# Two layer norms from one pass of statistics, their rows made by ScalarE, and routing steps moved up in the order of heads

## The chip, the cores and the metric

The kernel runs on one core of one Trainium2 chip. The metric is the device time of one execution in microseconds (us). The engines are TensorE (PE in the profile; PEld is its weight load), VectorE (DVE), ScalarE (ACT), GpSimd (POOL) and SyncE (SP), which issues the transfers. Each runs its own queue in order, and they wait for each other on semaphores.

## What is computed

x has 512 rows of 1024. Three residual blocks follow each other: cross-attention over 8192 rows of context (and x itself), block-local and global self-attention with 16 heads of 64, and a routed feed-forward. All three see a layer-normed x, and the third norms its input once more:

```python
x = x + xattn(layernorm(x), ctx, ctx, wq, wk, wv, wo)
x = x + attn(layernorm(x), Wq, bq, Wk, bk, Wv, bv)
x = x + ffn(layernorm(x), ln_gamma, ln_beta, spline_bases, spline_slopes, output_scale)

def ffn(x, ...):
    mu, var = mean(x), mean((x - mu) ** 2)
    xf = (x - mu) * rsqrt(var + 1e-5) * ln_gamma + ln_beta
    cluster_scores = sign(xf) @ cluster_sigs.T      # 8 clusters of 8 tiles
    tile_scores = sign(xf) @ tile_sigs.T            # 64 tiles of 16 columns
    tile_idx = argmax(tile_scores within the best cluster)
    x_slice = xf[:, the 16 columns of that tile]
    # min and max of x_slice over the rows of each tile, a spline in 16 pieces
    return x + delta placed in those 16 columns
```

The x in the last line is the once-normed row, so the kernel's output row is the residual plus the once-normed residual (the base) plus delta.

## The kernel before

The rows lie in four tiles of 128 (`NT`), one row per partition. Projections and cross-attention come first; self-attention is the last long stage. It runs over 64 heads of a tile, u = 16 i + h: tile i from 0 to 3, head h from 0 to 15. In each head

- TensorE makes the scores (L1984 and what follows; L1994 adds a mask for which GpSimd has written a flag, L527), then the transposes of the probabilities of head u-2 (L2017), then the value products of head u-3 (L2033);
- VectorE takes the rows' maximum (L1414) and makes a bias of it (L1418);
- ScalarE copies the transposes of head u-2 out of PSUM (L856, there is one bank for them, so the next head's transposes wait for this copy), then takes the Exp of head u (L848).

Beside the heads of tile i, the engines route tile i-1. VectorE's share is cut into steps of `route(i, step)`, and two tables, `beside` (for tile i-1) and `beside_later` (for tile i-2), say behind which head's bias each step stands. `heads_over` and `heads_add` (L1428, L1436) divide eight heads' outputs by their sums and add them to the residual `xres`. Steps 0 and 1 are the statistics of `xres` (half by half) and the variance; 2 normalises into `xln`; 3 is the statistics of `xln`; 4 normalises that into `xff`. GpSimd makes each power var^-0.5 (L465, `rsqrt`), of which VectorE refines a root (L920 to L923), adds `xln` to `xres` (`base`, L544), and multiplies `xff` by gamma and adds beta (`affine`, L536 and L538). ScalarE takes the sign of `xff` (L860). Steps 6 and 7 of VectorE are the product with the tiles' signs (L1487) and its sums (L1489), 8 and 9 the best cluster and the one-hot tile (L1493 to L1508), 10 and 11 the selection of the 16 columns (L1512, L1514), 12 the row's minimum and maximum (L1517 to L1524). TensorE transposes those (`mm_turn`, three matmuls, L2047 to L2049), ahead of head 6 of the tile after next, and `extremes` (L1531 to L1533) reads them.

```python
            beside = {6: (1,), 7: (2,), 8: (3,), 9: (4,), 14: (6,), 15: (7,)}
            beside_later = {0: (8, 9), 1: (10,), 2: (11,), 3: (12,)}
```

After the last head comes the tail. The end of tile 2's routing and all of tile 3's run on VectorE, step 5 taking the place of GpSimd's `affine` (L1464 and L1470), then the splines, and stores and a scatter end the program. The order of each engine's work is the order in which this code is written; nothing else sorts it.

## Time and profile before

| | us |
|---|---|
| median of 3 executions | 1253.59 (1253.23 to 1255.48) |
| the profiled execution | 1255.42 |
| its span, first to last instruction | 1253.5 |
| TensorE busy | 1203.0 (96%) |
| VectorE busy | 780.1 (62%) |
| ScalarE busy | 492.3 (39%) |
| GpSimd busy | 99.1 (8%) |

The profiled execution's own time lies 1.9 us over its span. Busy times are sums over the whole program: they don't tell which engine a stage waits for. For that one reads the chain of waits and the timelines of a stage.

### The profile page before, as it was taken

The numbers are of one execution on the slowest core, as the hardware profiler recorded it, in microseconds if no ns is written. First come the engines' busy times: TensorE is split into PE (matmuls) and PEld (weight loads), VectorE is DVE, ScalarE is ACT, GpSimd is POOL, SyncE is SP. The second block draws the span as 40 slices with busy tenths as digits, with TensorE's granted clock in tenths as the row PEclk, the third lists the DMA queues.
The fourth block names the chain that finished last, engine by engine and source line by source line (L and its number), as shares of the span: only waits on it lengthen the run. The fifth ranks groups of instructions, "written<-read, shape, count | busy, mean of one in ns | idle before, by whom it ended". The sixth has DMA issues, their size and how long they took to land.

```text
span 1253.5 us, 14759 instructions
## 1 busy us (share of the span) xinstructions
PE 1203.0 (96%) x5874; PEld 1002.1 (80%) x5874; DVE 780.1 (62%) x1068; ACT 492.3 (39%) x710; POOL 99.1 (8%) x149
## 2 busy tenths in 40 slices
PE   5999999999999999999999999999999999999963
PEld 4888888778888888888888888888778888789961
DVE  5332358875766746748657567444454437789997
ACT  4331334453432533443435325412233225566641
POOL 3000000000000000000000000000010012315541
PEclk8999999999999999999999999999999999999985
DMA  5222022232042141330421422341313100100001
GB/s 206 79 92 98 1 101 73 95 134 101 35 168 101 60 142 67 105 132 34 168 94 39 151 87 72 130 157 43 153 68 134 68 34 34 34 1 18 19 1 34
DMA packets 16580, 105.44 MB, mean 84 GB/s; under 512 B 2432, under 2 KB 2560, under 8 KB 4736
## 3 DMA queue, kind: packets, MB, share of 16 engines
q1 hardware_dynamic: 16224, 104.48, 23.0%
q8 instruction: 47, 0.77, 0.2%
q0 software_dynamic: 288, 0.02, 0.1%
q14 instruction: 21, 0.17, 0.0%
HBM read 102.38 MB, written 2.11 MB: 83 GB/s over the span
## 4 chain that ended last, share of the span: by engine, by line
PE 89%; DVE 6%; POOL 2%; ACT 1%; issue 1%; DMA 0%; POOLq 0%; DVEq 0%; ACTq 0%
PE psum L1643 53%; PE psum L1787 23%; PE psum L2033 3%; PE psum L1740 2%; PE psum L2017 2%; PE psum L1984 1%; PE psum L1994 1%; PE psum L1989 1%; PE psum L1653 1%; DVE hmax L1414 1%; PE psum L1997 1%; PE psum L1944 1%; PE psum L1678 0%; DVE stat L903 0%; POOL slot L509 0%
## 5 line engine op out<-in xcount | busy, mean ns | idle before, releaser
L1643 PE MATMUL psum<-slot,xT 128*128 128x512 f32 x1776 | 450.4, 391 | 0.9 <-issue 0.9
L1643 PEld LDWEIGHTS psum<-slot,xT 128*128 128x128 f32 x1776 | 332.4, 188 | 69.5 <-issue 1.3
L1643 PE MATMUL psum<-xT,slot 128*128 128x512 f32 x744 | 172.3, 391 | 0.6 <-POOL slot L509 0.6
L1787 PE MATMUL psum<-slot,qT 128*128 128x512 f32 x680 | 163.7, 392 | 2.3 <-DVE slot L1073 1.3
L1643 PEld LDWEIGHTS psum<-xT,slot 128*128 128x128 f32 x744 | 138.8, 188 | 30.0 <-POOL slot L509 1.0
L1787 PEld LDWEIGHTS psum<-slot,qT 128*128 128x128 f32 x680 | 126.4, 188 | 29.0 <-issue 3.3
L1787 PE MATMUL psum<-slot,qs 128*128 128x512 f32 x504 | 118.4, 389 | 0.0
L664 ACT CAST slot<-slot_raw 128x2048 fp32r<-128x2048 f32 x39 | 74.8, 1919 | 100.4 <-PE psum L1643 55.9
L1787 PEld LDWEIGHTS psum<-slot,qs 128*128 128x128 f32 x504 | 94.5, 188 | 19.6
L1643 PE MATMUL psum<-xslot,xT 128*128 128x512 f32 x240 | 93.5, 389 | 0.0
L1073 DVE TENSOR_TENSOR slot<-slot_raw,slot 128x2048 fp32r<-128x2048 f32 x39 | 89.0, 2287 | 4.8 <-ACT slot L664 3.6
L1151 DVE SCALAR_TENSOR_TENSOR oacc<-oacc,alpha_o,psum 128x512 f32<-128x512 f32 x64 | 47.5, 745 | 61.7 <-PE psum L1643 61.5
L465 POOL TENSOR_TENSOR rs<-var,power 128x1 f32<-128x1 f32 x16 | 8.8, 553 | 957.5 <-DVE var L909 956.7
L897 DVE TENSOR_TENSOR slot<-raw,slot 128x2048 fp32r<-128x2048 f32 x25 | 57.1, 2290 | 42.3 <-ACT slot L577 42.3
L640 ACT CAST xT<-psum 128x512 fp32r<-128x512 f32 x68 | 36.8, 594 | 107.3 <-PE psum L1740 107.3
L577 ACT CAST slot<-raw 128x2048 fp32r<-128x2048 f32 x27 | 51.6, 1915 | 66.0 <-PE psum L1643 60.4
L1643 PE MATMUL psum<-slot,qT 128*128 128x512 f32 x288 | 67.1, 391 | 1.5 <-DVE qT L935 1.5
L707 ACT ACTIVATE sp<-sp,nbias 128x512 f32<-128x512 f32 x48 | 34.2, 713 | 84.5 <-DVE adiff L1129 84.5
L1079 DVE TENSOR_TENSOR slot<-slot_raw,slot 128x2048 fp32r<-128x2048 f32 x17 | 38.8, 2286 | 43.3 <-ACT slot L684 43.3
L2033 PE MATMUL psum<-oacc,prob 128*128 128x64 f32 x512 | 64.1, 269 | 0.0
L1643 PEld LDWEIGHTS psum<-slot,qT 128*128 128x128 f32 x288 | 53.6, 188 | 12.6 <-issue 1.7
L2033 PEld LDWEIGHTS psum<-oacc,prob 128*128 128x128 f32 x512 | 62.2, 192 | 0.0
(236 smaller groups left out, 1444.1 us busy)
## 6 DMA issues: line engine op xcount, KB each, us to landing
slot_raw<-in_keys_dram SPq DMA_DIRECT2D x25, 1024.0 KB, 4.8
slot_raw<-in_values_dram SPq DMA_DIRECT2D x17, 1024.0 KB, 4.8
xslot_raw<-in_values_dram SPq DMA_DIRECT2D x15, 1024.0 KB, 4.8
xslot_raw<-in_keys_dram SPq DMA_DIRECT2D x7, 1024.0 KB, 4.8
xres<-in_x_dram SPq DMA_DIRECT2D x8, 512.0 KB, 4.5
raw<-in_wq_dram SPq DMA_DIRECT2D x4, 1024.0 KB, 6.5
raw<-in_wk_dram SPq DMA_DIRECT2D x4, 1024.0 KB, 4.8
raw<-in_wv_dram SPq DMA_DIRECT2D x4, 1024.0 KB, 4.8
```

The costliest lines, as they stand in the source:

```text
L577: nc.scalar.copy(dst, raw[:, par, :]).then_inc(piece_hi, 1)
L640: nc.scalar.copy(pT[:, 0, kt, :], psum[:, bank, :]).then_inc(t_hi, 1)
L664: nc.scalar.copy(lo_buf(k_buf(g, K_HI[f])), raw_buf(k_buf(g, K_LO[f]))).then_inc(k_hi[f], 1)
L707: nc.scalar.activation(at, psum[:, X_BANK + m, :] if pair and not half else at, ACT.Exp, bias=nbias[:, q:q + 1], scale=-X_SCALE if half el ...
L897: V.tensor_tensor(dst, raw[:, par, :], hi.bitcast(F32), ALU.subtract).then_inc(piece_lo, 1)
L1073: V.tensor_tensor(lo_buf(k_buf(g, K_LO[f])), k_raw(g, f), lo_buf(k_buf(g, K_HI[f])).bitcast(F32), ALU.subtract).then_inc(k_lo[f], 1)
L1079: V.tensor_tensor(lo_buf(lo[u]), raw_buf(lo[u]), lo_buf(hi[u]).bitcast(F32), ALU.subtract).then_inc(v_lo[u], 1)
L1151: V.scalar_tensor_tensor(out=o, in0=o, scalar=alpha_o[:, q:q + 1], in1=psum[:, PV_BANKS[dh][q], :], op0=ALU.mult, op1=ALU.add).then_inc(o_ ...
L1643: ins = nc.tensor.matmul(dst, st(a), mov(c), start=first and n == 0, stop=last and n == 2, skip_group_check=shared)
L1740: ins = nc.tensor.transpose(psum[:, bank, q * P:(q + 1) * P], sp[:, q, kt * P:(kt + 1) * P], ident[:])
L1787: ins = nc.tensor.matmul(psum[:, bank0 + m, :], q_part(f, a, c, m), half_rows(k_buf(g, (K_LO if b else K_HI)[f]), c), start=first and b == ...
L2033: ins = nc.tensor.matmul(psum[:, 4 + 2 * (i % 2) + h // 8, (h % 8) * HD:(h % 8 + 1) * HD], hpT[:, u % 2, kt * P:(kt + 1) * P], val[:, kt, ...
```

## The change

Of a row with mean m and variance v, the once-normed row is (x - m) r with r = (v + eps)^-0.5. Its mean is zero and its variance v / (v + eps), so the second norm's factor is, together with the first, (x - m) r' with r' = (v + eps v + eps (1 + eps))^-0.5. The new kernel makes both variances in step 1 from one set of statistics, one power of two columns on GpSimd (`rsqrt_pair`), and one root of two columns in step 2, with two small operations for bias and factors (`shifts`). Steps 3 and 4 and `xln` are gone. ScalarE makes the two rows: `twice_normed` writes `xff`, and `base` writes r x + x - r m over `xres`, which GpSimd and VectorE did before.

Steps stand elsewhere: `heads_over` of the second half in head 3 (4 before), `heads_add` of it in head 4 (5), steps 0, 1 and 2 in heads 4 to 6, the sign in head 12 (13), steps 6 to 12 from head 12 on (14), `heads_add` of the first half in head 14 (12). In the tail all of tile 2's steps now come ahead of tile 3's last outputs.

```diff
@@ memory and GpSimd
-        power = sb("power", [P, 1])
+        power = sb("power", [P, 2])
-        xln = late[:, 1, 0:D]
-        over = xln[:, 0:HALF]
+        over = late[:, 1, 0:HALF]
+            def rsqrt_pair(i):
+                n = 2 * (i % 2)
+                pool.wait_ge(ln_var, 2 * NT + i + 1)
+                nc.gpsimd.tensor_tensor(rs0[:, n:n + 2], var[:, n:n + 2], power[:], ALU.pow).then_inc(ln_pow, 1)
+                pool.wait_ge(ln_pow, 2 * NT + i + 1)
-            def base(i):
-                pool.wait_ge(xln_ready, i + 1)
-                nc.gpsimd.tensor_tensor(xres[:, i, :], xres[:, i, :], xln, ALU.add).then_inc(base_ready, 1)
-                pool.wait_ge(base_ready, i + 1)
...
-                        if h == 6:
-                            rsqrt(2 * NT + 2 * (i - 1), 2 * ((i - 1) % 2))
-                        if h == 7:
-                            base(i - 1)
+                        if h == 5:
+                            rsqrt_pair(i - 1)
                         if h == 8:
-                            rsqrt(2 * NT + 2 * (i - 1) + 1, 2 * ((i - 1) % 2) + 1)
-                        if h == 9:
                             affine(i - 1)
-            rsqrt(4 * NT - 2, 2 * ((NT - 1) % 2))
-            base(NT - 1)
-            rsqrt(4 * NT - 1, 2 * ((NT - 1) % 2) + 1)
+            rsqrt_pair(NT - 1)
@@ ScalarE
+            def twice_normed(i):
+                n = 2 * (i % 2) + 1
+                act.wait_ge(shifts_ready, i + 1)
+                if i >= 1:
+                    act.wait_ge(mm_ready, i)
+                nc.scalar.activation(xff, xres[:, i, :], ACT.Identity, bias=rsq[:, n, 0:1],
+                                     scale=rsq[:, n, 2:3]).then_inc(xff_ready, 1)
+            def base(i):
+                n = 2 * (i % 2)
+                act.wait_ge(shifts_ready, i + 1)
+                nc.scalar.activation(xres[:, i, :], xres[:, i, :], ACT.Identity, bias=rsq[:, n, 0:1],
+                                     scale=rsq[:, n, 1:2]).then_inc(base_ready, 1)
...
-                if u >= HEADS and u < NU and u % HEADS == 13:
+                if u >= HEADS and u < NU and u % HEADS == 12:
                     sign(u // HEADS - 1)
...
+                if u >= HEADS and u % HEADS == 7 and u < NU:
+                    twice_normed(u // HEADS - 1)
+                if u >= HEADS and u % HEADS == 8 and u < NU:
+                    base(u // HEADS - 1)
...
+            base(NT - 1)
             place_last()
@@ VectorE, heads_over
-                if hf == 0 and i >= 1:
-                    dve.wait_ge(base_ready, i)
@@ VectorE
+            def shifts(i):
+                n = 2 * (i % 2)
+                V.tensor_scalar(rsq[:, n:n + 2, 0], rsq[:, n:n + 2, 2], mv[:, n, 0:1], -1.0, ALU.mult, ALU.mult)
+                V.tensor_scalar(rsq[:, n, 1:2], rsq[:, n, 2:3], 1.0, None, ALU.add).then_inc(shifts_ready, 1)
@@ VectorE, route
                     half_stats(xres[:, i, :], n, 1)
-                    variance(n)
+                    dve.wait_ge(dve_step, chain.n)
+                    chain.link(V.bn_aggr(mv[:, n, :], stat[:, n].rearrange("p g s -> p (g s)")))
+                    chain.link(V.tensor_scalar(var[:, n:n + 1], mv[:, n, 1:2], EPS, None, ALU.add))
+                    V.scalar_tensor_tensor(out=var[:, n + 1:n + 2], in0=var[:, n:n + 1], scalar=EPS,
+                                           in1=mv[:, n, 1:2], op0=ALU.mult, op1=ALU.add).then_inc(ln_var, 1)
                 elif step == 2:
-                    normalise(xres[:, i, :], xln, k, n, xln_ready)
-                elif step == 3:
-                    dve.wait_ge(xln_ready, i + 1)
-                    stats(xln, n + 1)
-                elif step == 4:
-                    normalise(xln, xff, k + 1, n + 1, xff_ready)
+                    dve.wait_ge(ln_pow, 2 * NT + i + 1)
+                    a, b, c = (rsq[:, n:n + 2, m] for m in range(3))
+                    chain.link(V.tensor_tensor(a, rs0[:, n:n + 2], rs0[:, n:n + 2], ALU.mult))
+                    chain.link(V.tensor_tensor(a, a, var[:, n:n + 2], ALU.mult))
+                    chain.link(V.tensor_scalar(b, a, -0.5, 1.5, ALU.mult, ALU.add))
+                    chain.link(V.tensor_tensor(c, b, rs0[:, n:n + 2], ALU.mult))
+                    if i < NT - 1:
+                        shifts(i)
                 elif step == 5:
                     dve.wait_ge(affine_full, 32)
-                    c = root(k + 1, n + 1)
...
-                        V.scalar_tensor_tensor(out=xff[:, cols], in0=xln[:, cols], scalar=mv[:, n + 1, 0:1],
+                        V.scalar_tensor_tensor(out=xff[:, cols], in0=xres[:, i, cols], scalar=mv[:, n, 0:1],
                                                in1=gam[:, cols], op0=ALU.subtract, op1=ALU.mult).then_inc(dve_step, 1)
...
+                    shifts(i)
@@ VectorE, the table and the tail
-            beside = {6: (1,), 7: (2,), 8: (3,), 9: (4,), 14: (6,), 15: (7,)}
-            beside_later = {0: (8, 9), 1: (10,), 2: (11,), 3: (12,)}
+            beside = {5: (1,), 6: (2,), 12: (6,), 13: (7,), 14: (8,), 15: (9,)}
+            beside_later = {0: (10,), 1: (11,), 2: (12,)}
...
-                if h == 12:
+                if h == 14:
                     heads_add(i, 0)
-                if h == 13:
+                if u == NU - 1:
                     route(i, 0)
                 if i >= 1:
+                    if h == 3:
+                        heads_over(i - 1, 1)
                     if h == 4:
-                        heads_over(i - 1, 1)
-                    if h == 5:
                         heads_add(i - 1, 1)
+                        route(i - 1, 0)
...
-            for step in (8, 9, 10):
+            for step in (10, 11, 12):
                 route(NT - 2, step)
             heads_over(NT - 1, 1)
             heads_add(NT - 1, 1)
-            for tile, step in ((-1, 1), (-2, 11), (-1, 2), (-1, 3), (-2, 12), (-1, 5)):
-                route(NT + tile, step)
+            route(NT - 1, 1)
             extremes(NT - 2)
+            route(NT - 1, 2)
+            route(NT - 1, 5)
```

On ScalarE, heads 7 to 12 of tile 3, the old queue has only the sign between the Exps and copies (here heads 12 and 13):

```order
L848 ACTIVATE prob,hsum<-psum,hbias 128x512
L856 COPY prob<-psum 128x512
L848 ACTIVATE spare,hsum<-psum,hbias 128x512
L860 ACTIVATE slot<-late 128x1024
L856 COPY prob<-psum 128x512
```

The new queue, from the Exp of head 7 (the row of `spare`) on:

```order
L842 ACTIVATE spare,hsum<-psum,hbias 128x512
L858 ACTIVATE late<-xres,rsq 128x1024
L850 COPY prob<-psum 128x512
L842 ACTIVATE prob,hsum<-psum,hbias 128x512
L865 ACTIVATE xres<-xres,rsq 128x1024
L850 COPY prob<-psum 128x512
```

Two passes over 1024 columns stand between the Exps of heads 7 and 9 and the copies behind them.

On VectorE, in the tail before, from the last row maximum's bias on (`tsc`, `csc`: scores of tiles and clusters; `xs`: the selected columns; `late`: xff and xln):

```order
L1418 TENSOR_SCALAR hbias<-hmax 128x1
L1489 TENSOR_REDUCE tsc<-slot 128x64
L1493 TENSOR_REDUCE csc<-tsc 128x8
L1495 SCALAR_TENSOR_TENSOR csc<-csc,steps 128x8
L1497 TENSOR_REDUCE small<-csc 128x1
L1498 TENSOR_SCALAR csc<-csc,small 128x8
```

and further down, behind the last outputs:

```order
L1514 TENSOR_REDUCE xs<-late 128x16
L920 SCALAR_TENSOR_TENSOR rsq<-rs,var 128x1
L922 TENSOR_SCALAR rsq<-rsq 128x1
L923 TENSOR_TENSOR rsq<-rsq,rs 128x1
L929 TENSOR_SCALAR late<-xres,mv,rsq 128x1024
L903 BN_STATS stat<-late 128x6 x2
L908 BN_AGGR mv<-stat 128x2
L909 TENSOR_SCALAR var<-mv 128x1
```

The same place in the new kernel, from the second variance of tile 3 on (`tmm`: tile 2's extremes):

```order
L1469 SCALAR_TENSOR_TENSOR var<-var,mv 128x1
L1555 TENSOR_REDUCE tmm<-psum 64x1
L1556 TENSOR_REDUCE tmm<-psum 64x1
L1557 CAST slot<-psum 64x128
L1475 TENSOR_TENSOR rsq<-rs 128x2
L1476 TENSOR_TENSOR rsq<-rsq,var 128x2
L1477 TENSOR_SCALAR rsq<-rsq 128x2
L1478 TENSOR_TENSOR rsq<-rsq,rs 128x2
L1487 SCALAR_TENSOR_TENSOR late<-xres,mv,late 128x512 x2
```

The second normalising pass and the second statistics are gone, and tile 2's extremes stand between the variance and the root.

## Rows read from the trace of the kernel before

**Rows 1.** The page's part 4: shares of the chain that ended last, by engine.

```profile
PE 89%; DVE 6%; POOL 2%; ACT 1%; issue 1%; DMA 0%; POOLq 0%; DVEq 0%; ACTq 0%
```

**Rows 2.** Timeline, TensorE, heads stage: start us, us, engine, line, operation, wait before.

```profile
1111.14 0.48 PE L1984 MATMUL psum<-slot,qT 128*128 128x512 f32 x1
...
1151.30 0.47 PE L1984 MATMUL psum<-slot,qT 128*128 128x512 f32 x1
...
1151.99 0.66 PE L2017 MATMUL psum<-ident,prob 128*128 128x128 f32 x4
...
1153.29 0.48 PE L1984 MATMUL psum<-slot,qT 128*128 128x512 f32 x1
...
1154.30 0.63 PE L2017 MATMUL psum<-ident,prob 128*128 128x128 f32 x4 [0.15 <-ACT prob L856]
...
1155.85 0.47 PE L1984 MATMUL psum<-slot,qT 128*128 128x512 f32 x1
...
1176.04 0.47 PE L1984 MATMUL psum<-slot,qT 128*128 128x512 f32 x1
...
1177.98 0.48 PE L1984 MATMUL psum<-slot,qT 128*128 128x512 f32 x1
...
1206.70 0.47 PE L1984 MATMUL psum<-slot,qT 128*128 128x512 f32 x1
```

**Rows 3.** Timeline of ScalarE: before the value projection, then in the heads stage.

```profile
932.64 1.24 ACT L592 ACTIVATE oacc<-xres,rsq 128x1024 f32<-128x1024 f32 x1 [0.76 <-POOL rsq L480]
933.79 0.56 ACT L586 CAST xT<-psum 128x512 fp32r<-128x512 f32 x1
...
1113.01 0.70 ACT L848 ACTIVATE prob<-psum,hbias 128x512 f32<-128x512 f32 x1
...
1138.40 1.06 ACT L860 ACTIVATE slot<-late 128x1024 fp32r<-128x1024 f32 x1 [0.67 <-POOL late L538]
...
1152.90 0.69 ACT L848 ACTIVATE prob<-psum,hbias 128x512 f32<-128x512 f32 x1 [1.48 <-DVE hbias L1418]
...
1153.58 0.58 ACT L856 COPY prob<-psum 128x512 f32<-128x512 f32 x1
```

**Rows 4.** Timeline of VectorE from the last row maximum to the tail's middle.

```profile
1207.72 0.69 DVE L1414 TENSOR_REDUCE hmax<-psum 128x1 f32<-128x512 f32 x1
...
1208.52 1.21 DVE L1489 TENSOR_REDUCE tsc<-slot 128x64 f32<-128x1024 f32 x1
...
1210.67 0.22 DVE L1502 SCALAR_TENSOR_TENSOR tsc<-tsc,steps 128x64 f32<-128x64 f32 x1
...
1212.99 0.20 DVE L1424 RECIPROCAL hinv<-hsum 128x8 f32<-128x8 f32 x1
...
1215.72 1.85 DVE L1514 TENSOR_REDUCE xs<-late 128x16 f32<-128x1024 f32 x1
1217.61 0.22 DVE L920 SCALAR_TENSOR_TENSOR rsq<-rs,var 128x1 f32<-128x1 f32 x1
...
1218.24 0.81 DVE L929 TENSOR_SCALAR late<-xres,mv,rsq 128x1024 f32<-128x1024 f32 x1
...
1220.88 0.72 DVE L1521 TENSOR_SCALAR tsc<-slot 128x64 f32<-128x64 f32 x1
...
1222.27 0.22 DVE L920 SCALAR_TENSOR_TENSOR rsq<-rs,var 128x1 f32<-128x1 f32 x1 [0.16 <-POOL rs L465]
...
1225.57 0.28 DVE L1531 TENSOR_REDUCE tmm<-psum 64x1 f32<-64x128 f32 x1
...
1227.47 1.22 DVE L1489 TENSOR_REDUCE tsc<-slot 128x64 f32<-128x1024 f32 x1
```

**Rows 5.** One line's durations (min/median/max ns); then two groups of GpSimd by line.

```profile
L1436 DVE TENSOR_TENSOR xres<-xres,late x8: 681/692/2398, 1105.4 to 1214.0; 128x512 f32<-128x512 f32 x8
...
L465 POOL TENSOR_TENSOR rs<-var,power 128x1 f32<-128x1 f32 x16 | 8.8, 553 | 957.5 <-DVE var L909 956.7
...
L479 POOL TENSOR_TENSOR rsq<-rsq,rs 128x1 f32<-128x1 f32 x8 | 1.5, 191 | 0.7
```

More of the change, by code:

```diff
@@ L245, in program @@
         spread_ready, ssign_full, ssign_ready = sem("spread_ready"), sem("ssign_full"), sem("ssign_ready")
-        xln_ready, base_ready = sem("xln_ready"), sem("base_ready")
+        shifts_ready, base_ready = sem("shifts_ready"), sem("base_ready")
         xff_ready, gamma_done = sem("xff_ready"), sem("gamma_done")
@@ L464, in rsqrt @@
                 pool.wait_ge(ln_var, k + 1)
-                nc.gpsimd.tensor_tensor(rs0[:, n:n + 1], var[:, n:n + 1], power[:], ALU.pow).then_inc(ln_pow, 1)
+                nc.gpsimd.tensor_tensor(rs0[:, n:n + 1], var[:, n:n + 1], power[:, 0:1], ALU.pow).then_inc(ln_pow, 1)
                 pool.wait_ge(ln_pow, k + 1)
+            def rsqrt_pair(i):
[3 more added lines that the diff above has]
+                pool.wait_ge(ln_pow, 2 * NT + i + 1)
             def shift(k, n):
@@ L1436, in heads_add @@
                 chain.link(V.tensor_tensor(r, r, over, ALU.add))
+            def shifts(i):
+                n = 2 * (i % 2)
+                V.tensor_scalar(rsq[:, n:n + 2, 0], rsq[:, n:n + 2, 2], mv[:, n, 0:1], -1.0, ALU.mult, ALU.mult)
+                V.tensor_scalar(rsq[:, n, 1:2], rsq[:, n, 2:3], 1.0, None, ALU.add).then_inc(shifts_ready, 1)
             def route(i, step):
-                k = 2 * NT + 2 * i
                 oh = onehot[:, i, :]
@@ L1469, in route @@
                         dve.wait_ge(dve_step, done + hf + 1)
-                        V.scalar_tensor_tensor(out=xff[:, cols], in0=xff[:, cols], scalar=c, in1=bet[:, cols],
-                                               op0=ALU.mult, op1=ALU.add).then_inc(xf_ready, 1)
+                        V.scalar_tensor_tensor(out=xff[:, cols], in0=xff[:, cols], scalar=rsq[:, n + 1, 2:3],
+                                               in1=bet[:, cols], op0=ALU.mult, op1=ALU.add).then_inc(xf_ready, 1)
+                    shifts(i)
                 elif step == 6:
```

## The prediction

> **What bounds the kernel now.** First the chain of work that ended last: 89% of the span is TensorE, 6% VectorE [rows 1]. Nothing that the change touches runs before the heads stage, which begins near 1075 us, so two stretches matter: the heads and the tail behind them. In the second, VectorE's timeline has instruction on instruction from 1207.72 us on, with one wait of 0.16 us in 20 us [rows 4]: there the chain is VectorE's.
>
> In the heads stage the reader should look at where each head's scores matmul starts (L1984) [rows 2]. Undisturbed, two heads of tiles 1 and 2 are 1.99 us apart (1151.30 to 1153.29) and those of tile 3 1.94 us (1176.04 to 1177.98). Heads 16 to 48 take 64.90 us for 32 x 1.99 = 63.7 us, plus about 0.25 us for the three transposes of routing that stand ahead of head 38: 0.9 us of stalls. Heads 48 to 63 take 30.66 us for 15 x 1.94 + 0.25 = 29.35: 1.3 us of stalls. Together TensorE loses **2.2 us** there and runs at full pace otherwise. The mechanism is seen once, at head 37: its transposes (L2017) start 1.01 us after its scores instead of 0.69 us, 0.14 us after ScalarE's copy ended (1153.58 + 0.58), and that copy stood behind an Exp that had waited 1.48 us for VectorE's row maximum [rows 2, 3]. So a head's copy must end 0.55 us (0.69 less 0.14) after the next head's scores begin. ScalarE's own head is an Exp (0.68 us to the next instruction) and a copy (0.58): some 1.2 of 1.99 us.
>
> **Part 1: the tail, on VectorE.** Its start t0 is the end of the last row maximum and bias, 1208.52 [rows 4]. From there VectorE never waits for TensorE until the sign products end at 1227.47, so each instruction counts. What goes:
> - Steps 7 and 8 of tile 2, now in heads 13 and 14 of tile 3: 1208.52 to 1210.67, -2.15 us.
> - The first root, the first normalising pass, the second statistics and their variance, gone with the second norm: from 1217.61 to 0.16 us before 1220.88, -3.11 us.
> - Step 12 of tile 2 took 1.55 us, of which 0.16 us waiting for GpSimd and 0.72 in a small operation (L1521) that starts while GpSimd adds the base (L544). ScalarE makes the base now; taken at 0.2, as the small operations before 1212.99 average, L1521 loses 0.5. -0.69 us.
>
> What comes:
> - One half statistics of tile 3 moved behind the last maximum, +0.61. A second variance, +0.20. A root of four chained operations for three, +0.13.
> - The sign pass on ScalarE had the three extremes operations (0.2 us each, from 1225.57) beside it. They now stand earlier, so VectorE waits or makes the shifts there: +0.22.
> - The wait for the power. GpSimd's answer comes the power's own time and some 0.40 us after VectorE starts the variance (an estimate: 0.15 the variance, two hand-overs near the 0.14 us between copy and transposes above); the extremes cover 0.68 us of it. The power of 128x1 takes 0.55 us, the same engine's product of 128x1 0.19 [rows 5], so the power itself is 0.36. For 128x2 the trace has no row: between 0.55 (width costs nothing) and 0.91 (it is paid twice). Neither row is nearer in kind, so I take the middle, 0.73: +0.45 us (+0.27 to +0.63).
>
> Sum: -5.95 + 1.61 = **-4.34 us**, -4.5 to -4.15 with the power's bounds. The last output product is no new bound: VectorE asked for it 4.5 us after t0 (1212.99) without a wait and now asks 5.7 us after t0 (0.61 + steps 9 and 10, 2.32, + step 11, 1.89, + step 12, 0.86). Behind 1227.47 nothing changes: ScalarE's base of tile 3 (1.24 us) is wanted only some 20 us later.
>
> **Part 2: VectorE in the heads.** A maximum and its bias take 0.80 us (1207.72 to 1208.52 [rows 4]), so a head leaves VectorE 1.99 - 0.80 = 1.19 us for other work. The new order gives it in heads 12 to 1: step 6 (1.24, as step 7), 7 and 8 (2.15), an addition (0.72), 9 and 10 (2.32), 11 (1.89): 8.32 us against six times 1.19. The addition's 0.72 is the unblocked row with its hand-over; the others are distances between rows. So the maximum of head 2 is **1.2 us late**. An Exp on time starts 1.87 us after its scores (head 16: 1111.14, 1113.01 [rows 2, 3]); 1.2 late, it is done at 3.75, the copy behind it at 4.35, and the limit is 2 x 1.99 + 0.55 = 4.53: no stall. The old order gave 7.60 us of it, all but the addition, to the five heads 14 to 2 and was 1.65 us late at head 3: that is the 0.32 us at head 37 and the like in tile 3. **Gone.** The addition of the first half (L1436) took up to 2.40 us for 0.69 [rows 5], when it met GpSimd's gamma and beta; it now stands in head 14, past them, and the sign no longer waits for them in ScalarE's queue. **Gone too.** All 2.2 us of stalls have a cause that the change takes away.
>
> **Part 3: ScalarE in the heads.** The two new passes are the price. A pass of this shape is in the trace, in the norms before the projections: 1.24 us, and the next instruction 1.15 us after its start [rows 3]. They stand behind the Exp of heads 7 and 8. With S the scores of head 7 and everything on time: Exp ends S+2.55, pass S+3.70, copy S+4.28 (limit S+4.53), Exp S+4.86, second pass S+6.0, copy S+6.6; its limit is S+6.52. So about 0.1 us is lost when all is on time, and every late 0.1 us of VectorE adds nearly 0.1. VectorE is late at head 7 by about 0 (tile 1), 0.2 (tile 2, after the transposes' 0.25 us) and 0.5 us (tile 3, whose head is 0.05 us shorter), plus some 0.2 us in head 6 if the power takes 0.73. Stalls: 0.3 + 0.5 + 1.0 = **+1.8 us** (0.55: +1.1; 0.91: +2.4). The sign, one head earlier, ends S+3.6 after head 11's scores and its copy at S+4.1: hidden; with its cover gone it would cost up to 0.4 us a tile.
>
> Here the trace speaks first against the change: the pass that VectorE does from SBUF in 0.81 us [rows 4] takes ScalarE 1.24 [rows 3]. The Trainium skill ("ScalarE: Activation LUTs", Rules for kernel authors) says to use VectorE, not ScalarE, for add and multiply. By that rule six passes lose 6 x 0.43 = 2.6 us and the sum would end near 1252; the rows give the pass idle time on ScalarE instead, except for the last tenths.
>
> **Part 4: what the tail starts from.** In heads 12 to 14 of tile 3 VectorE has 4.11 us of work for 3 x 1.14: the last maximum is 0.7 us late, and t0 is 2.5 us after the last scores. Before it was 1.8 (1206.70 to 1208.52), since TensorE had been held back too: **+0.7 us**.
>
> GpSimd loses the four additions of the base and four of its powers; they were beside other work. Its flags for head 9 now wait behind the pair's power and are needed four heads later. The stores of tiles 0 and 1 start at other times with nothing behind them. Nothing.
>
> **Sum.** Stalls -2.2 + 1.8, lateness +0.7, tail -4.3: **-4.1 us**. The profiled execution took 1255.42 us for a span of 1253.5; it gives 1251.3. It lies 1.8 us over the median 1253.59, to which the prediction is held: **1249.5 us**.
>
> **Rivals.**
> - *ScalarE fits.* The power takes 0.55 and the copies keep a tenth or two. For it: VectorE idles in heads 7, 9 and 10. Against it: the limit is missed by 0.1 us even on time. Stalls 0 to 1.1: -4.8 to -6.0, 1248.2.
> - *The heads give back more.* The power takes 0.91 us or more and tile 3 loses over 1.5 us: -2.6 to -3.3, 1250.6.
> - *The change does not do what it says in the tail*: the wait for the power and for the sign take the place of what was removed, or each of the six passes costs the 0.43 us by which ScalarE is slower (1.24 against 0.81 [rows 3, 4]), 2.6 us on top. For it: both waits are on VectorE's chain, and ScalarE has a limit behind each pass. -1.0 to -2.4, 1252.
> - *Slower: ScalarE becomes the bound of the heads.* Place: the copies behind the nine passes (six new, three signs). If each holds TensorE for its full time, 6 x 1.15 + 3 x 0.96 = 9.8 us comes and 2.2 goes: 9.8 - 2.2 + 0.7 - 4.3 = +4.0, 1257.6. It decides from 0.65 us a pass on. Against it: the old sign, of 1.06 us with a wait of 0.67 ahead of it [rows 3], left all stalls of the old heads together at 2.2 us.
>
> **How the numbers follow.** Forecast 0.47, ScalarE fits 0.27, more given back 0.14, tail does not 0.09, slower 0.03. The range 1247.0 to 1251.7 holds the first two and most of the third; the runs before lie 2 us apart, so I leave it that wide. 0.2% (2.5 us) is about what a measurement of this kernel tells from no change. Below 1251.1 lie the first two and nearly all of the third: faster 0.87, same 0.10, slower 0.03.
>
> **What would show it.** Heads 2 to 4 without a stall; starts of the scores of heads 9 and 10 of a tile pushed by 0.1 to 0.5 us, each behind a copy; no L1436 above 0.7 us; heads 16 to 63 about 0.4 us shorter; the tail from the last bias to the end of the sign products 14.6 us for 18.95; the paired power near 0.7 us. It is wrong if copies behind the passes hold TensorE by over 0.7 us each, if the tail shortens by under 3.5 us, or if another engine ends the tail.

## The result and the profile after

| us | before | changed |
|---|---|---|
| median of 7 executions each | 1255.62 (1253.23 to 1255.79) | 1250.90 (1248.70 to 1251.41) |
| ratio of the times, 95% interval | | 0.9964, 0.9954 to 0.9973 |
| the profiled execution, its span | 1255.42, 1253.5 | 1251.18, 1249.4 |
| VectorE, ScalarE, GpSimd busy | 780.1, 492.3, 99.1 | 765.1, 499.9, 85.6 |

The changed kernel is 0.36% faster, some 4.5 us (3.4 to 5.8). Executions of either kernel fall on two levels about 2.3 us apart, and the profiles show the same step in the start of head 16 (1109.0 to 1109.1 us in four of the profiles below, 1110.8 to 1111.5 in the others), so the stages are timed from the scores of head 16 on.

The chain of the page after, where [rows 1] had 89% and 6%:

```profile
PE 90%; DVE 5%; ACT 2%; POOL 1%; issue 1%; DMA 0%; POOLq 0%; DVEq 0%; ACTq 0%
```

VectorE's part is smaller and ScalarE's larger. The four stages, each from a start of one row to a start of another (t0: first VectorE instruction behind the last bias; signs: the product with the signs of tile 3 is done, next is the sum over tiles), with the kernels of the experiments. Each row is one profile; the second profile of e5 gives the same stages within 0.1 us (sum 136.38), so differences of some tenths are read from here, and not from the whole times, whose intervals are over 2 us wide:

| us | heads 16 to 63 | scores of head 63 to t0 | t0 to signs | signs to end | sum |
|---|---|---|---|---|---|
| before | 95.56 | 1.82 | 18.95 | 26.03 | 142.36 |
| changed | 95.03 | 2.37 | 14.43 | 26.06 | 137.89 |
| e1, arithmetic alone | 95.43 | 1.80 | 15.61 | 26.12 | 138.96 |
| e2, moves alone | 96.27 | 2.80 | 18.60 | 26.19 | 143.86 |
| e9, moves, base on ScalarE | 96.15 | 2.48 | 17.92 | 26.14 | 142.69 |
| e4, second pass at head 10 | 94.44 | 2.68 | 14.43 | 26.08 | 137.63 |
| e5, one pass on VectorE | 93.45 | 2.38 | 14.44 | 26.21 | 136.48 |
| e3, both on VectorE | 93.68 | 2.38 | 14.55 | 26.05 | 136.66 |
| e6, a third pass | 99.66 | 2.38 | 14.43 | 26.07 | 142.54 |
| e7, addition at head 12 | 95.04 | 2.38 | 14.43 | 26.11 | 137.96 |
| e8, spread | 93.45 | 2.57 | 15.16 | 26.13 | 137.31 |
| e10, spread, old tail order | 93.45 | 2.58 | 13.39 | 26.18 | 135.60 |

The changed kernel wins 4.47 us by this sum: 4.52 in the tail, 0.53 in the heads, less 0.55 for a later t0. Between the spans it is 4.1, since head 16 began 0.37 us later in the changed kernel's profile.

The tail, VectorE's timeline of the changed kernel (the columns of [rows 4]):

```profile
1208.11 0.69 DVE L1429 TENSOR_REDUCE hmax<-psum 128x1 f32<-128x512 f32 x1
1208.84 0.15 DVE L1433 TENSOR_SCALAR hbias<-hmax 128x1 f32<-128x1 f32 x1
1208.91 0.68 DVE L918 BATCH_NORM_STATS2 stat<-xres 128x6 f32<-128x512 f32 x1
...
1214.50 0.20 DVE L1439 RECIPROCAL hinv<-hsum 128x8 f32<-128x8 f32 x1
...
1217.34 0.16 DVE L1469 SCALAR_TENSOR_TENSOR var<-var,mv 128x1 f32<-128x1 f32 x1
...
1218.38 0.16 DVE L1475 TENSOR_TENSOR rsq<-rs 128x2 f32<-128x2 f32 x1 [0.29 <-POOL rs L471]
...
1219.17 1.42 DVE L1487 SCALAR_TENSOR_TENSOR late<-xres,mv,late 128x512 f32<-128x512 f32 x2
...
1223.34 1.22 DVE L1513 TENSOR_REDUCE tsc<-slot 128x64 f32<-128x1024 f32 x1
```

One root stands where there were two [rows 4], tile 2's cluster step is gone from behind the last bias, and half the statistics has come. VectorE waits once, 0.29 us, for the paired power. Two lines' durations (min/median/max ns):

```profile
L471 POOL TENSOR_TENSOR rs<-var,power x4: 699/705/711, 1124.8 to 1217.6; 128x2 f32<-128x2 f32 x4
...
L1448 DVE TENSOR_TENSOR xres<-xres,late x8: 682/682/693, 1110.4 to 1215.5; 128x512 f32<-128x512 f32 x8
```

The paired power takes 0.705 us, and no addition meets GpSimd any more (2398 ns at most before [rows 5]).

The heads: tile 3's pair of passes, ScalarE and then TensorE of the changed kernel:

```profile
1192.69 0.69 ACT L842 ACTIVATE prob<-psum,hbias 128x512 f32<-128x512 f32 x1 [0.63 <-DVE hbias L1433]
...
1193.37 1.23 ACT L858 ACTIVATE late<-xres,rsq 128x1024 f32<-128x1024 f32 x1
1194.50 0.57 ACT L850 COPY prob<-psum 128x512 f32<-128x512 f32 x1
1194.96 0.70 ACT L842 ACTIVATE prob<-psum,hbias 128x512 f32<-128x512 f32 x1
...
1195.64 1.24 ACT L865 ACTIVATE xres<-xres,rsq 128x1024 f32<-128x1024 f32 x1
1196.77 0.58 ACT L850 COPY prob<-psum 128x512 f32<-128x512 f32 x1
```

```profile
1194.03 0.48 PE L2010 MATMUL psum<-slot,qT 128*128 128x512 f32 x1
...
1195.21 0.63 PE L2043 MATMUL psum<-ident,prob 128*128 128x128 f32 x4 [0.33 <-ACT prob L850]
1195.68 1.00 PE L2059 MATMUL psum<-oacc,prob 128*128 128x64 f32 x8
1196.49 0.48 PE L2010 MATMUL psum<-slot,qT 128*128 128x512 f32 x1
...
1198.77 0.47 PE L2010 MATMUL psum<-slot,qT 128*128 128x512 f32 x1
```

The copy ends at 1195.07, 1.04 us after head 57's scores, for a limit of 0.55. The transposes start 0.14 us later, and the next two scores come 2.46 and 2.28 us apart for 1.94. So it is in each tile: 0.23 us lost in tile 1 (in head 26, which is head 10 of the tile), 0.20 and 0.30 in tile 2 (heads 41 and 42), 0.52 and 0.34 in tile 3 (heads 57 and 58), 1.6 us together. No other head stalls, but for the 0.25 us of the three transposes.

### The profile page after: what moved, and what is told of

Same layout as the page of the kernel before. It is cut to its first block, busy times and chain, and to the rows that moved or that the text cites. A ratio compares the mean times of both kernels' runs of the same rounds, so it can differ in the third digit from the quotient of the medians.

```text
span 1249.4 us, 14726 instructions
## 1 busy us (share of the span) xinstructions
PE 1203.8 (96%) x5874; PEld 1003.3 (80%) x5874; DVE 765.1 (61%) x1049; ACT 499.9 (40%) x717; POOL 85.6 (7%) x141
## 4 chain that ended last, share of the span: by engine, by line
PE 90%; DVE 5%; ACT 2%; POOL 1%; issue 1%; DMA 0%; POOLq 0%; DVEq 0%; ACTq 0%
PE psum L1669 53%; PE psum L1813 23%; PE psum L2059 4%; PE psum L2043 2%; PE psum L1766 2%; PE psum L2010 1%; PE psum L2015 1%; PE psum L2020 1%; PE psum L1679 1%; PE psum L2023 1%; PE psum L1970 1%; PE psum L1704 0%; POOL slot L515 0%; ACT slot L571 0%; DVE xs L1538 0%
## 5 line engine op out<-in xcount | busy, mean ns | idle before, releaser
L464 POOL TENSOR_TENSOR rs<-var,power 128x1 f32<-128x1 f32 x8 | 4.4, 555 | 918.0 <-DVE var L924 917.6
```

## Experiments

### Which half of the change brings it: e1 and e2

e1 keeps the new arithmetic and puts every step back where the old tables had it:

```diff
-            beside = {5: (1,), 6: (2,), 12: (6,), 13: (7,), 14: (8,), 15: (9,)}
-            beside_later = {0: (10,), 1: (11,), 2: (12,)}
+            beside = {6: (1,), 7: (2,), 14: (6,), 15: (7,)}
+            beside_later = {0: (8, 9), 1: (10,), 2: (11,), 3: (12,)}
...
-                if u >= HEADS and u % HEADS == 7 and u < NU:
+                if u >= HEADS and u % HEADS == 8 and u < NU:
                     twice_normed(u // HEADS - 1)
```

> Only the new arithmetic (one pass of statistics, one power for both norms, rows on ScalarE), every step in the head where the kernel before had it, its passes on ScalarE behind the Exp of heads 8 and 9. My theory (arithmetic and places each take a part of the tail, the stalls of heads 2 to 5 belong to the places, those behind the passes to the arithmetic): the tail from the last bias to the end of the sign products takes 15.7 to 16.1 us (18.95 before, 14.43 changed); the last maximum is as late as before, t0 1.8 us after the last scores; the stalls behind heads 2 to 5 return (0.2 to 0.4 us a tile) and those behind the passes stay: heads 16 to 63 take 95.3 to 96.3 us (95.56 before, 95.03 changed). In all 1.5 to 3 us under the kernel before. Rival A (the places bring it all): the tail stays above 18 us. Rival B (the arithmetic brings it all): the tail is 14.5 us and the time that of the changed kernel, 4.6 us under.

Measured: ratio to before 0.9971 (0.9959 to 0.9982), by the stages 3.40 us less, of it 3.34 in the tail (15.61 us). The heads stay at 95.43 us, but their stalls are others: before lost 1.3 us in heads 12 to 14 of the tiles, and e1 loses none there; in heads 37 and 53 it loses 1.2 us for 0.9 (2.98 us from head 37's scores to head 38's where before had 2.56 [rows 2]), and behind the new passes 0.8. All eight additions took 0.68 to 0.69 us. In the tail the power costs nothing, since tile 2's column sums run meanwhile:

```profile
1215.90 0.16 DVE L1469 SCALAR_TENSOR_TENSOR var<-var,mv 128x1 f32<-128x1 f32 x1
1215.98 1.85 DVE L1538 TENSOR_REDUCE xs<-late 128x16 f32<-128x1024 f32 x1
1217.86 0.16 DVE L1475 TENSOR_TENSOR rsq<-rs 128x2 f32<-128x2 f32 x1
```

The tail is 0.1 us below the range expected for it, the total 0.4 above the gain expected.

e2 is the kernel before with the new places for its old steps, 3 and 4 among them:

```diff
-            beside = {6: (1,), 7: (2,), 8: (3,), 9: (4,), 14: (6,), 15: (7,)}
+            beside = {5: (1,), 6: (2,), 7: (3,), 8: (4,), 12: (6,), 13: (7,), 14: (8,), 15: (9,)}
...
-            for tile, step in ((-1, 1), (-2, 11), (-1, 2), (-1, 3), (-2, 12), (-1, 5)):
-                route(NT + tile, step)
+            route(NT - 1, 1)
             extremes(NT - 2)
+            route(NT - 1, 2)
+            route(NT - 1, 3)
+            route(NT - 1, 5)
```

> Only the moves: two passes of statistics, two powers and the base on VectorE and GpSimd as before, every step in the head and in the order in which the changed kernel has it. My theory: the tail loses steps 7 and 8 of tile 2 (-2.15) and gains one half's statistics (+0.61): 17.2 to 17.6 us. No pass on ScalarE in the heads, so the stalls behind heads 8 and 9 (1.6 us in all) are absent and heads 16 to 63 take 93.4 to 94.6 us, against 95.03 changed and 95.56 before; t0 2.3 to 2.5 us after the last scores. In all 2 to 3.5 us under the kernel before. Rival B (the arithmetic brings it all): the tail stays at 18.5 us or more and the time within 1 us of before. Rival C (the stalls of heads 9 and 10 come from VectorE being late, not from ScalarE's passes): they stay although the passes are gone, heads 16 to 63 at 95 us.

Measured: ratio 1.0004 (0.9995 to 1.0014), and by the stages 1.50 us *more* than before. My expectation was wrong by 3.5 us at the least: the ratio, which allows -0.6 to +1.8 us, excludes it too. Rival B named the tail (over 18.5 us) and the time within 1 us of before. Tail 18.60 us, heads 96.27 us, t0 2.80 us after the last scores. In the tail, VectorE and then GpSimd:

```profile
1220.38 0.15 DVE L909 TENSOR_SCALAR var<-mv 128x1 f32<-128x1 f32 x1
1222.01 0.22 DVE L920 SCALAR_TENSOR_TENSOR rsq<-rs,var 128x1 f32<-128x1 f32 x1 [1.47 <-POOL rs L465]
```

```profile
1218.93 2.35 POOL L544 TENSOR_TENSOR xres<-xres,late 128x1024 f32<-128x1024 f32 x1 [1.63 <-DVE late L929]
1221.35 0.55 POOL L465 TENSOR_TENSOR rs<-var,power 128x1 f32<-128x1 f32 x1
```

Before, step 12 of tile 2 stood over that wait and left 0.16 us of it [rows 4]. With tile 2's steps moved ahead, nothing does. The heads lose 2.8 us, over half of it in heads 43 and 59, in head 11 of their tiles and not in 9 and 10, as rival C has it.

So the two halves are not additive. Alone they give -3.4 and +1.5 us, together -4.5: the arithmetic is what makes the moves pay, by 2.6 us of the stages. By the ratios it would be 1.4 us, but each of them is uncertain by over 1 us.

### Why the moves alone fail: e9

Either GpSimd's base addition is in the way, or the steps themselves are too much for VectorE. e9 is e2 with the base on ScalarE:

```diff
-            def base(i):
-                pool.wait_ge(xln_ready, i + 1)
-                nc.gpsimd.tensor_tensor(xres[:, i, :], xres[:, i, :], xln, ALU.add).then_inc(base_ready, 1)
...
+                if u >= HEADS and u % HEADS == 8 and u < NU:
+                    base(u // HEADS - 1)
...
                     normalise(xres[:, i, :], xln, k, n, xln_ready)
+                    if i < NT - 1:
+                        shifts(i)
```

> The kernel with only the moves (two passes of statistics, two powers), and one piece of the new arithmetic: the base is made by ScalarE behind the Exp of head 8 (in the tail behind the signs) and no longer by GpSimd between its two powers; VectorE has two small operations more. My theory of why the moves alone brought nothing (GpSimd's addition of 2.35 us stands ahead of the second power in its queue: the tail waits 1.47 us for that power, and in heads 6 to 9 the second root and pass slip into the head with the extremes): the wait goes to about 0.2 us, the tail takes 17.2 to 17.5 us for 18.60; heads 16 to 63 take 93.6 to 95.0 us for 96.27. In all 2 to 4 us under the kernel with only the moves. Rival (the moved steps themselves are too much for VectorE, whoever adds the base): the wait moves elsewhere, heads stay above 95.8 us and the time within 1.3 us of the kernel with only the moves.

Measured: 142.69 us by the stages, 1.17 less than e2, and ratio 1.0001 (0.9992 to 1.001). The rival held: heads 96.15 us, and 3.04 us from head 58's scores to head 59's. In the tail the wait shrank to 0.80 us, not to 0.2; GpSimd is free, but the power (0.55) and its two hand-overs have nothing beside them:

```profile
1220.76 0.22 DVE L922 SCALAR_TENSOR_TENSOR rsq<-rs,var 128x1 f32<-128x1 f32 x1 [0.80 <-POOL rs L465]
```

In the heads of tile 3, VectorE:

```profile
1191.06 1.27 DVE L905 BATCH_NORM_STATS2 stat<-late 128x6 f32<-128x512 f32 x2
...
1194.13 0.81 DVE L931 TENSOR_SCALAR late<-late,mv,rsq 128x1024 f32<-128x1024 f32 x1
...
1195.46 0.67 DVE L1416 TENSOR_REDUCE hmax<-psum 128x1 f32<-128x512 f32 x1
...
1196.24 0.68 DVE L1416 TENSOR_REDUCE hmax<-psum 128x1 f32<-128x512 f32 x1
```

Two maxima with nothing between them mean that the second's scores were there before the first was done. In heads 4 to 8 the old arithmetic asks VectorE for two passes, two half statistics and a root more than the new; the moves put an addition and the first statistics into head 4, ahead of them. GpSimd's addition was the smaller part (0.68 us of the tail, 0.12 of the heads). What is left is VectorE's load. It is not the two passes by themselves: e3 below has both of them on VectorE, with one set of statistics and one root, and its heads take 93.68 us. Between the two stand the second statistics and variance (1.62 us, from 1191.06 to 1192.68), the second root, and ScalarE's pass for the base; no run takes these one by one.

### What ScalarE's passes cost: e6, e4, e5, e3

e6 puts a third pass, its result unused, ahead of the twice normed one:

```diff
+                nc.scalar.activation(hidden, xres[:, i, :], ACT.Identity, bias=rsq[:, n, 0:1],
+                                     scale=rsq[:, n, 2:3])
                 nc.scalar.activation(xff, xres[:, i, :], ACT.Identity, bias=rsq[:, n, 0:1],
```

> The changed kernel with one more pass of the same shape on ScalarE in each of tiles 0 to 2, ahead of the twice normed one, its result not used. My theory (after the pass of head 7 a copy has 0.1 us or less to its limit): each added pass holds TensorE for most of its pitch of 1.15 us: heads 16 to 63 take 97.6 to 98.5 us for 95.03, the tail is as it was. Rival (ScalarE idles 0.8 us a head and takes the pass up; the stalls of 1.6 us have another cause): 95.0 to 96.2 us.

Measured, on one execution: heads 99.66 us, 4.63 more and over the range expected (97.6 to 98.5). Tiles 1 and 2 lose 1.12 us each more than in the changed kernel, the pitch of a pass (1.13). That there is nothing left to take a pass up is confirmed. Tile 3 loses 2.39 more, which I had not expected:

```profile
1196.13 0.91 PE L2046 MATMUL psum<-ident,prob 128*128 128x128 f32 x4 [1.46 <-ACT prob L851]
1196.83 1.81 PE L2062 MATMUL psum<-oacc,prob 128*128 128x64 f32 x8
1198.39 0.77 PE L2013 MATMUL psum<-slot,qT 128*128 128x512 f32 x1
```

The busy time by stretch shows the clock (PEclk, the third from the last):

```profile
1194.60:1196.10 1.50, 0.07 (x1) 0.01 (x1) 0.84 (x2) 1.50 (x3) 0.44 (x1) 1.00 0.00 0
1196.10:1197.60 1.50, 1.47 (x9) 1.50 (x9) 0.00 (x0) 1.50 (x3) 1.50 (x1) 0.58 0.05 11
1197.60:1199.10 1.50, 1.50 (x7) 1.40 (x7) 0.00 (x0) 1.34 (x4) 1.42 (x2) 0.50 0.00 0
1199.10:1200.60 1.50, 1.50 (x12) 1.36 (x11) 0.69 (x1) 0.26 (x1) 1.40 (x2) 0.78 0.00 0
```

Behind a wait of 1.46 us TensorE was granted 0.50, that is 1.2 GHz, for some 3 us (ahead of it 1.00, that is 2.4 GHz), and the eight value products took 1.81 us for 1.00. The wait in tile 2 of the same run, 1.19 us, was followed by products of 1.00 us:

```profile
1162.56 0.63 PE L2046 MATMUL psum<-ident,spare 128*128 128x128 f32 x4 [1.19 <-ACT prob L851]
1163.02 1.00 PE L2062 MATMUL psum<-oacc,prob 128*128 128x64 f32 x8
```

e4 moves the second pass two heads down:

```diff
-                if u >= HEADS and u % HEADS == 8 and u < NU:
+                if u >= HEADS and u % HEADS == 10 and u < NU:
                     base(u // HEADS - 1)
```

> The changed kernel with one edit: ScalarE's pass for the base stands behind the Exp of head 10 for head 8, so that the two passes of a tile are three heads apart. My theory (a copy misses its limit by tenths because a second pass follows before ScalarE has caught up): 0.75 to 0.8 us of spare time in each head win back 1.15 us in two heads, so the 1.6 us of stalls falls to 0.5 us or less; heads 16 to 63 take 93.9 to 94.5 us for 95.03, the tail stays 14.4 us, the time 0.7 to 1.2 us under the changed kernel. Rival (the stall is made by VectorE's lateness, or each pass costs on its own): stalls stay at 1.3 to 1.9 us and the time is the same as the changed kernel's within 0.3 us.

Measured: heads 94.44 us, in the range, with stalls of 0.22 (head 41), 0.23 (52) and 0.55 us (57): the ones of the first pass (heads 41 and 57) stay, those of the second went. The one in head 52 is new; VectorE is 0.2 to 0.3 us later in heads 48 to 51 than in the changed kernel. But the time is only 0.26 us less by the stages, for 0.7 to 1.2 expected (ratio to before 0.9961, 0.9948 to 0.9973): t0 is 2.68 us after the last scores for 2.37. VectorE now waits for the sign, which stands behind the later pass in ScalarE's queue, and its queue is full from there to t0:

```profile
1199.66 1.23 DVE L1511 TENSOR_TENSOR slot<-slot 128x1024 fp32r<-128x1024 f32 x1 [0.20 <-ACT slot L870]
```

Half of what TensorE won went back where VectorE ends the stage.

e5 takes the once normed pass off ScalarE. VectorE makes `xff` as (x - m) r' in head 7, and the base stays on ScalarE, behind the Exp of head 9:

```diff
+                elif step == 4:
+                    V.tensor_scalar(xff, xres[:, i, :], mv[:, n, 0:1], rsq[:, n + 1, 2:3], ALU.subtract,
+                                    ALU.mult).then_inc(xff_ready, 1)
...
-            beside = {5: (1,), 6: (2,), 12: (6,), 13: (7,), 14: (8,), 15: (9,)}
+            beside = {5: (1,), 6: (2,), 7: (4,), 12: (6,), 13: (7,), 14: (8,), 15: (9,)}
```

The expectations call that pass "once normed"; it is the one that the changed kernel names `twice_normed`.

> The changed kernel with the once normed pass of tiles 0 to 2 on VectorE in head 7 (0.81 us for ScalarE's 1.24) and the base alone on ScalarE, behind the Exp of head 9. My theory: VectorE has 1.19 us to spare in head 7 and the pass takes 0.81, so its maximum stays on time; ScalarE has one pass a tile with a head to spare: stalls 0.2 us or less in all for 1.6; heads 16 to 63 take 93.6 to 94.2 us for 95.03; 1.0 to 1.6 us under the changed kernel. Rival (VectorE cannot take a pass without being late, as GpSimd's operations on the shared rows hold it up): the stalls move to heads 8 and 9 and stay above 1 us.

Measured: heads 93.45 us, no gap over the pace but the three transposes; 1.41 us less than changed by the stages. A second run of the same kernel agreed (93.44, 2.39, 14.42; ratio to before 0.9950, 0.9936 to 0.9963, the first 0.9958, 0.9941 to 0.9974):

> The kernel with the once normed pass on VectorE in head 7 and the base on ScalarE in head 9, again, beside the spread kernel on the same chip: heads 16 to 63 93.5 us, t0 2.4 us after the last scores, tail 14.4 us; 0.9 us over the spread kernel if step 9 left the tail there without anything in its place, the same as it within 0.3 us if not.

```profile
1191.75 0.80 DVE L1483 TENSOR_SCALAR late<-xres,mv,rsq 128x1024 f32<-128x1024 f32 x1
1192.59 0.69 DVE L1429 TENSOR_REDUCE hmax<-psum 128x1 f32<-128x512 f32 x1
```

e3 gives both passes to VectorE, in head 7 (the base as x times 1 + r, less m r):

```diff
+                    V.tensor_scalar(xres[:, i, :], xres[:, i, :], rsq[:, n, 1:2], rsq[:, n, 0:1], ALU.mult,
+                                    ALU.add).then_inc(base_ready, 1)
```

> The changed kernel with both passes of tiles 0 to 2 on VectorE in head 7 (0.81 us each from SBUF) and none on ScalarE in the heads. By the Trainium skill (ScalarE: Activation LUTs, Rules for kernel authors), whose rule gives such passes to VectorE, this is the better place; it should be at least as good as the kernel with one pass on each engine (93.45 us for heads 16 to 63). My theory: head 7 leaves VectorE 1.19 us and the two take 1.65, so the maximum of head 8 is 0.5 to 0.7 us late and nothing stalls by that; but the second pass runs while GpSimd multiplies by gamma (2.37 us), and a pass from SBUF that meets it can take up to 2.4 us: then the maximum of head 8 is 2 us late and TensorE loses 0.3 to 1 us a tile: heads 16 to 63 between 93.5 (not blocked) and 95.5 us (blocked in each tile).

Measured: heads 93.68 us, 1.23 us less than changed by the stages; ratio to before 0.9958 (0.9943 to 0.9973). VectorE's passes, then GpSimd beside them:

```profile
1191.47 0.81 DVE L1480 TENSOR_SCALAR late<-xres,mv,rsq 128x1024 f32<-128x1024 f32 x1
1192.31 0.81 DVE L1483 TENSOR_SCALAR xres<-xres,rsq 128x1024 f32<-128x1024 f32 x1
```

```profile
1192.42 2.93 POOL L542 TENSOR_TENSOR late<-late 128x1024 f32<-128x1024 f32 x1 [1.67 <-DVE late L1480]
1195.43 2.37 POOL L544 TENSOR_TENSOR late<-late 128x1024 f32<-128x1024 f32 x1
```

No pass of VectorE was held up (0.80 to 0.81 us in all three tiles). It was GpSimd's product that took 2.93 us for 2.37, off the path. So one or two passes on VectorE are as good as each other within 0.2 us, and either beats two on ScalarE.

### Is the addition's move worth anything: e7

```diff
-                if h == 14:
+                if h == 12:
                     heads_add(i, 0)
```

> The changed kernel with the addition of the first half's outputs back in head 12 from head 14. The prediction counted this move as one that frees a stall, since before the addition met GpSimd's gamma and beta (2.40 us for 0.69). Theory of the prediction (the move matters): some additions take over 1.2 us again, and heads 16 to 63 grow by 0.3 us or more. Rival (GpSimd starts gamma one head earlier in the changed kernel and is done by head 11, so the addition would be free in head 12 as well): every addition 0.68 to 0.70 us, heads 95.0 us, t0 and tail as they were, the time the same within 0.2 us.

Measured: every stage the same within 0.05 us; ratio to before 0.9966 (0.9953 to 0.9979).

```profile
L1448 DVE TENSOR_TENSOR xres<-xres,late x8: 681/682/786, 1105.7 to 1215.4; 128x512 f32<-128x512 f32 x8
```

The rival held, with one addition at 0.79 us. With GpSimd's shorter work the addition meets nothing in head 12; e1 says the same, with its addition in head 12 too and GpSimd's steps where before had them. The move would have done it as well: in e2, with GpSimd's old work, a head earlier, and the addition in head 14, all eight took 0.68 to 0.69 us. Either is enough, so in the changed kernel the move adds nothing.

### A faster version: e8 and e10

e8 starts from e5 and moves the sign to head 11 and steps 6 to 9 to heads 11 to 14, which takes step 9 out of the tail; its tail puts the column sums behind the variance, as e1's:

```diff
-            beside = {5: (1,), 6: (2,), 7: (4,), 12: (6,), 13: (7,), 14: (8,), 15: (9,)}
+            beside = {5: (1,), 6: (2,), 7: (4,), 11: (6,), 12: (7,), 13: (8,), 14: (9,)}
...
-                if h == 11:
+                if h == 10:
                     heads_over(i, 0)
-                if h == 14:
+                if h == 12:
                     heads_add(i, 0)
```

> The kernel with the once normed pass on VectorE in head 7 and the base on ScalarE in head 9, with routing spread further: the first half's outputs are taken in head 10 and added in head 12, the sign stands in head 11, steps 6 to 9 in heads 11 to 14, and in the tail the column sums of tile 2 (1.85 us) stand behind tile 3's variance, the extremes behind the last normed rows. GpSimd is done with gamma and beta some 0.4 us before ScalarE reaches the sign of head 11. My theory: no stall in the heads (93.4 to 93.7 us, as without these moves); t0 2.2 to 2.5 us after the last scores; the tail loses step 9 (1.05), the wait of 0.29 for the power and some of the 0.1 before the sign: 12.9 to 13.2 us for 14.44. 1.3 to 1.6 us under the kernel without these moves, about 7.5 under the kernel before: ratio 0.994. Rival (no more can be moved: GpSimd's gamma and beta block the addition in head 12, or ScalarE's sign waits and a copy behind it holds TensorE): stalls of 0.3 us or more a tile, and the gain is below 0.5 us.

Measured: heads 93.45 us, as expected, but a tail of 15.16 us for 12.9 to 13.2, and ratio 0.9956 (0.9942 to 0.9969): by the stages 0.83 us more than e5, where 1.3 to 1.6 less was expected. The rival's reason did not hold either, as no head stalls. With so little ahead of it VectorE reached TensorE's last product:

```profile
1208.02 1.21 DVE L1541 TENSOR_TENSOR late<-late,slot 128x1024 f32<-128x1024 f32 x1
1211.44 0.20 DVE L1439 RECIPROCAL hinv<-hsum 128x8 f32<-128x8 f32 x1 [2.22 <-PE psum L2065]
```

e10 is e8 with the changed kernel's tail order, tile 2's steps 10, 11 and 12 first:

> The spread kernel of the run before, with the changed kernel's order in the tail again (steps 10, 11 and 12 of tile 2, then the second half's outputs). In the run before VectorE waited 2.22 us in the tail for TensorE's last product, which was ready 4.03 us after t0, since only step 10 stood ahead of it. My theory: with steps 10 to 12 ahead (0.6 + 1.26 + 1.9 + 0.8 = 4.56 us) that wait is gone, and the tail is that of the changed kernel less step 9 (1.05): 13.3 to 13.5 us for 14.43 changed and 15.16 in the run before; the heads stay at 93.45 us, t0 2.5 us after the last scores. About 2.4 us under the changed kernel and 0.9 under the kernel with the once normed pass on VectorE alone, 7 us under the kernel before: ratio 0.9945. Rival (another engine ends the tail once VectorE is this early): the tail stays above 14 us.

Measured: tail 13.39 us, no wait for the product, 0.30 us for the power. Median 1248.28 us (1246.55 to 1249.17), ratio to before 0.9945 (0.9931 to 0.9958); by the stages 6.76 us less than before and 2.29 less than the changed kernel (by the ratios the intervals of the two still touch). Beside it on the same chip the second run of e5 had a median of 1249.01; by the stages e10 is 0.78 us under it.

## Why the prediction came out

The forecast was -4.1 us against the profiled execution; the spans say -4.1, the stages -4.47, the ratio -4.5. Its terms as printed add up to -4.04, so the stages gave 0.4 us more: 0.18 in the tail, 0.13 in the heads, 0.15 in t0. The time itself, forecast at 1249.5 us, was 1250.90, inside the range by 0.8 us. That the gain was larger and the time still came out above the forecast lies in the reference: 1253.59 us was the median of three executions, and of seven it is 1255.62.

- **The tail, forecast -4.34.** It was -4.52: 14.43 us for 14.6. The power of 128x2 took 0.705 us for the 0.73 taken, and the wait 0.29 for 0.45: from the start of the second variance to the root it is 1.04 us for the 1.13 counted, and 0.75 us of it is covered for 0.68. e1 carries the removal's part: with the arithmetic alone the tail is 15.61 us.
- **Stalls in the heads, -2.2 and +1.8.** Heads 2 to 4 have none. Behind the passes 0.23, 0.50 and 0.86 us were lost in tiles 1 to 3, 1.6 in all, for 0.3, 0.5 and 1.0. The heads are 0.53 us shorter, for 0.4. VectorE was late as Part 2 and Part 3 have it: the Exp of head 2 by 1.3 us for 1.2, that of head 7 by 0.24, 0.51 and 0.68 us in the three tiles for 0.2, 0.4 and 0.7. The stalls lie in the heads 9 and 10 of a tile and so push the scores of heads 10 and 11, one head later than the text said. The rule of the copy's limit gave each tile within 0.15 us, and e5 and e3, with fewer passes or none on ScalarE in the heads, lost 0 to 0.25.
- **The later t0, +0.7.** It was +0.55.
- **The old stalls of heads 12 to 14.** Here the reason failed, not the sum. Part 2 lays them on the 2.40 us additions and the sign, and counts them gone by the addition's new head. e7 and e1 put the addition back without a cost. The trace before names another cause for 0.9 of the 2.2 us: head 14's scores wait for their flag (L527), which GpSimd writes only behind gamma and beta (L536, L538). GpSimd, then TensorE, of the kernel before:

```profile
1136.00 2.36 POOL L538 TENSOR_TENSOR late<-late 128x1024 f32<-128x1024 f32 x1
1138.46 6.33 POOL L527 TENSOR_SCALAR slot<-slot,ident 16x128 fp32r<-16x128 f32 x11
```

```profile
1139.30 0.47 PE L1984 MATMUL psum<-slot,qT 128*128 128x512 f32 x1
...
1204.64 0.47 PE L1984 MATMUL psum<-slot,qT 128*128 128x512 f32 x1 [0.26 <-POOL slot L527]
```

  The flag of head 30 is written at 1139.15 and its scores start 0.15 us later; heads 46 and 62 start 0.15 us behind their flags too. These three heads came 0.23, 0.22 and 0.45 us late. In the changed kernel and in e1, e5 and e7 GpSimd, rid of the base and a power, is through with gamma and beta earlier, and every flag is written 2.6 us or more ahead of its scores. In heads 30, 46 and 62 some 0.25 us more went where the copy stood behind the sign. No run moves the flags alone, so this is read from the trace and not tried.
- **A saving that was two.** Part 1 and Part 2 price the moves and the arithmetic side by side, as if each stood alone. e2 shows that the moves by themselves gain nothing, and by the stages cost 1.5 us. The sum was not hurt, since the changed kernel has both, but I then expected 2 to 3.5 us from the moves alone, and that was wrong.
- **Not foreseen:** head 16 began 0.37 us later in the profile of the changed kernel. It is within what the start-up of any kernel here varies by, and hides 0.37 us of the gain between the spans.

The rivals: *ScalarE fits* fails by 1.6 us of stalls, though by the time alone (-4.5 for -4.8 to -6.0) it was near. *The heads give back more* fails by the power (0.705 us) and tile 3 (0.86 us). *The tail does not do it* fails by the 0.29 us wait. *ScalarE becomes the bound* is the one that e6 makes real: with a pass more a tile, ScalarE costs 4.6 us, and the kernel falls back to before's time (142.54 for 142.36).

On where the passes belong: VectorE's 0.81 us stand against ScalarE's 1.23. e5 moves three of the six passes, 1.3 us by the difference of durations, and wins 1.4; e3 moves all six, 2.6 us by that, and wins 1.2. The Trainium skill ("ScalarE: Activation LUTs", Rules for kernel authors) gives add and multiply to VectorE, and the runs agree in direction. The gain is not the passes' difference, though; it is the stalls of 1.6 us that the copies behind ScalarE's passes made, and it could not be more than these.

## What to carry to other kernels

Price a step by the limit of the instruction queued behind it, not by its own duration: a 1.23 us pass cost 0.27 us on average, and one more of the same cost 1.1, or 2.4 where the clock fell behind it. Ask of each stall what released it, as the place alone misleads: additions of 2.40 us stood beside stalls that a flag of GpSimd made. A reordering and a saving of arithmetic can depend on each other, so run each alone before crediting either. Work that is moved out of a tail may have been the cover of a wait on another engine (0.16 us turned into 1.47 in e2, and none into 2.22 in e8), so look at what each hand-over of a small operation has beside it in the new order.

## What the runs showed of the hardware

- A wait of 1.46 us on TensorE was followed by a granted clock of 0.50 (1.2 GHz) for some 3 us, which cost 1.3 us on top of the wait; a wait of 1.19 us was not (e6).
- When VectorE's pass over SBUF started 0.1 us ahead of GpSimd's product, GpSimd was the one held: 2.93 us for 2.37, and VectorE's 0.81 us unchanged (e3). Before, the addition that came later than GpSimd took 2.40 us for 0.69 [rows 5]. That the later one is held fits both, but was not tried by itself.
- GpSimd's power of 128x2 takes 0.705 us (changed kernel), that of 128x1 0.55 [rows 5]: the second column costs 0.15.
